# Attention scores in blocks of 32 queries, with the odd batches' tokens kept halves exchanged

## What was changed

Each score call of 64 queries becomes two of 32 queries: the batch's last 32 with all 64 keys, then its first 32 with its first 32 keys only (all keys in the first iteration). Each writes 32 partitions of PSUM. In odd batches the two halves of the 64 tokens are stored exchanged, from the load of x to the store of the output, so that four calls in a row write four different quarters of the partitions. The cos, sin and mask tables get a second, exchanged copy, made on VectorE at the start; x, the output and some small weights move in three DMAs where one or two were.

```diff
+        tables = sb(outer, "tables", [P, 3, 2, T])
+        cos, sin, causal = (tables[:, k, :, :].rearrange("p b t -> p (b t)") for k in range(3))
...
+        T2 = T // 2
+        LAYOUT = ((slice(0, T), slice(0, T)), (slice(T, T + T2), slice(T + T2, P)),
+                  (slice(T + T2, P), slice(T, T + T2)))
...
             for t in range(PAIRS):
-                sp.dma_start(resid[:, t, :], xt[:, t, :]).then_inc(x_tile_loaded[t], 16)
+                for rows, at in LAYOUT:
+                    sp.dma_start(resid[rows, t, :], xt[at, t, :]).then_inc(x_tile_loaded[t], 16)
...
             def store(t):
                 sp.wait_ge(x3_done, t + 1)
-                sp.dma_start(ot[t], final[:, t % 2, :]).then_inc(stored[t % 2], 16)
+                for rows, at in LAYOUT:
+                    sp.dma_start(ot[t][at, :], final[rows, t % 2, :]).then_inc(stored[t % 2], 16)
...
                 for h in range(2):
-                    for b in range(4 * h, 4 * h + 4):
+                    for r in range(2 * h, 2 * h + 2):
                         for j in range(2):
-                            col = (score_columns(b, j) % 8) * T
-                            for half in range(2):
-                                last = mm(ps[half * T:(half + 1) * T, BANK_SCORE + h, col:col + T],
-                                          q_rot[:, j, b, half, :], k_rot[:, b * T:(b + 1) * T],
-                                          start=True, stop=True)
+                            for late in (1, 0):
+                                for half in range(2):
+                                    for b in range(2):
+                                        at = late if b == 0 else 1 - late
+                                        keys = slice(0, T) if late or first else slice(at * T2, at * T2 + T2)
+                                        out_rows = slice(half * T + at * T2, half * T + at * T2 + T2)
+                                        col = (score_columns(2 * r + b, j) % 8) * T
+                                        tok = (2 * r + b) * T
+                                        last = mm(ps[out_rows, BANK_SCORE + h, col + keys.start:col + keys.stop],
+                                                  q_rot[:, j, 2 * r + b, half, at * T2:at * T2 + T2],
+                                                  k_rot[:, tok + keys.start:tok + keys.stop], start=True, stop=True)
                     last.then_inc(scored, 1)
...
             dve.wait_ge(const_loaded, 16)
+            natural = const[:, 0:3 * T].rearrange("p (k t) -> p k t", k=3)
+            v.tensor_copy(tables[:, :, 0, :], natural)
+            for at in range(2):
+                v.tensor_copy(tables[:, 0:2, 1, at * T2:at * T2 + T2], natural[:, 0:2, T2 - at * T2:T - at * T2])
+            v.tensor_copy(tables[:, 2, 1, :], natural[:, 2, :]).then_inc(tables_copied, 1)
+
+            dve.wait_ge(tables_copied, 1)
+            for q in range(4):
+                rows, value = slice(q * T2, q * T2 + T2), MASKED if q % 2 else 0.0
+                last = v.memset(tables[rows, 2, 1, (1 - q % 2) * T2:(2 - q % 2) * T2], value)
+            last.then_inc(tables_set, 1)
```

More of the change, by code:

```diff
@@ L80, in decoder_layer @@
         const = sb(outer, "const", [P, CONSTS])
-        cos, sin = const[:, COS:COS + T], const[:, SIN:SIN + T]
-        causal, ident = const[:, MASK:MASK + T], const[:, IDENT:IDENT + P]
+        ident = const[:, IDENT:IDENT + P]
+        tables = sb(outer, "tables", [P, 3, 2, T])
+        cos, sin, causal = (tables[:, k, :, :].rearrange("p b t -> p (b t)") for k in range(3))
         blocks = sb(outer, "blocks", [P, 4, P])
@@ L171, in decoder_layer @@
         wk_loaded, wqkv_loaded, wo_loaded = sem("wk_loaded"), sem("wqkv_loaded"), sem("wo_loaded")
+        tables_copied, tables_set = sem("tables_copied"), sem("tables_set")
         x_turned, x_high_done, x_low_done = sem("x_turned"), sem("x_high_done"), sem("x_low_done")
@@ L218, in decoder_layer @@
         ALL = G * CHUNKS
-        SMALL, BLOCKS, BIASES = 16 * 9, 16 * 8, 16 * 6
+        SMALL, BLOCKS, BIASES = 16 * 9, 16 * 10, 16 * 7
         def over_groups(iteration, finish):
@@ L253, in _ @@
             for c in range(1, CHUNKS):
-                sp.dma_start(resid[:, c * PAIRS:(c + 1) * PAIRS, :],
-                             xt[:, c * PAIRS:(c + 1) * PAIRS, :]).then_inc(x_loaded[c], 16)
+                for rows, at in LAYOUT:
+                    sp.dma_start(resid[rows, c * PAIRS:(c + 1) * PAIRS, :],
+                                 xt[at, c * PAIRS:(c + 1) * PAIRS, :]).then_inc(x_loaded[c], 16)
             sp.dma_start(bo_row, attn_bo.partition_broadcast(P)).then_inc(bo_loaded, 16)
@@ L270, in _ @@
                 sp.dma_start(bias_rows[:, k, :], bias.partition_broadcast(P)).then_inc(bias_loaded, 16)
[L271 to L274, removed]
+            for b in range(2):
+                sp.dma_start(bias_cols[b * T:(b + 1) * T, 0:1],
+                             x_bv.rearrange("(p o) -> p o", o=1)).then_inc(bias_loaded, 16)
+            for rows, at in LAYOUT:
+                sp.dma_start(bias_cols[rows, 1:2],
+                             x_bo[at.start % T:(at.stop - 1) % T + 1].rearrange("(p o) -> p o", o=1))\
+                    .then_inc(bias_loaded, 16)
             sp.wait_ge(biased, TILES)
-            for k, w in enumerate((x_wq, x_wk, x_wv, x_wo)):
+            for k, w in ((1, x_wk), (2, x_wv)):
                 for b in range(2):
                     sp.dma_start(blocks[b * T:(b + 1) * T, k, 0:T], w).then_inc(blocks_loaded, 16)
+            for rows, at in LAYOUT:
+                sp.dma_start(blocks[rows, 0, 0:T], x_wq[at.start % T:(at.stop - 1) % T + 1, :])\
+                    .then_inc(blocks_loaded, 16)
+            for rows, at in LAYOUT:
+                cols = slice(rows.start % T, (rows.stop - 1) % T + 1)
+                half = slice(0, T) if rows.start == 0 else slice(T, P)
+                sp.dma_start(blocks[half, 3, cols], x_wo[:, at.start % T:(at.stop - 1) % T + 1])\
+                    .then_inc(blocks_loaded, 16)
             load_wo(1)
@@ L312, in _ @@
             for s in stored:
-                sp.wait_ge(s, 16 * TILES // 2)
+                sp.wait_ge(s, 16 * len(LAYOUT) * TILES // 2)
         @block.tensor
@@ L323, in turn_x @@
                 if c:
-                    pe.wait_ge(x_loaded[c], 16)
+                    pe.wait_ge(x_loaded[c], 16 * len(LAYOUT))
                 for t in range(c * PAIRS, (c + 1) * PAIRS):
                     if c == 0:
-                        pe.wait_ge(x_tile_loaded[t], 16)
+                        pe.wait_ge(x_tile_loaded[t], 16 * len(LAYOUT))
                     if t >= 6:
@@ L790, in apply_last @@
                 if t >= 2:
-                    act.wait_ge(stored[t % 2], 16 * (t // 2))
+                    act.wait_ge(stored[t % 2], 16 * len(LAYOUT) * (t // 2))
                 act.wait_ge(offset_done[2], t + 1)
@@ L927, in times_cos @@
                 slot, bank = (c + j) % 2, BANK_PROJ + j % 2
+                if n == 0 and j == 0:
+                    dve.wait_ge(tables_set, 1)
                 dve.wait_ge(swap_done, ROPE_TILES * n + j + 1)
@@ L930, in times_cos @@
                     dve.wait_ge(rotated, ROPE_TILES * n + j - 1)
-                v.tensor_tensor(by_cos[:, slot, :].rearrange("p (b t) -> p b t", t=T),
-                                ps[:, bank, :].rearrange("p (b t) -> p b t", t=T),
-                                cos.unsqueeze(1).to_broadcast([P, 8, T]), ALU.mult).then_inc(cos_done, 1)
+                v.tensor_tensor(by_cos[:, slot, :].rearrange("p (b t) -> p b t", t=2 * T),
+                                ps[:, bank, :].rearrange("p (b t) -> p b t", t=2 * T),
+                                cos.unsqueeze(1).to_broadcast([P, 4, 2 * T]), ALU.mult).then_inc(cos_done, 1)
             def shift(m):
@@ L940, in shift @@
                         dve.wait_ge(pt_turned, 2 * m)
-                    v.tensor_tensor(prob[:, 8 * h:8 * h + 8, :],
-                                    ps[:, BANK_SCORE + h, :].rearrange("p (a s) -> p a s", s=T),
-                                    causal.unsqueeze(1).to_broadcast([P, 8, T]), ALU.add).then_inc(masked, 1)
+                    v.tensor_tensor(prob[:, 8 * h:8 * h + 8, :].rearrange("p (a b) s -> p a (b s)", b=2),
+                                    ps[:, BANK_SCORE + h, :].rearrange("p (a s) -> p a s", s=2 * T),
+                                    causal.unsqueeze(1).to_broadcast([P, 4, 2 * T]), ALU.add).then_inc(masked, 1)
                 for h in range(2):
@@ L1336, in rotate @@
                 part = swapped[:, slot, :].rearrange("p (b t) -> p b t", t=T)
-                gp.tensor_tensor(part, part, sin.unsqueeze(1).to_broadcast([P, 8, T]), ALU.mult)\
+                pairs = swapped[:, slot, :].rearrange("p (b t) -> p b t", t=2 * T)
+                if first and j == 0:
+                    pool.wait_ge(tables_set, 1)
```

(1 more changed line is left out.)

## What the kernel has to compute

```python
q = _apply_rope(q, cos, sin)
k = _apply_rope(k, cos, sin)
qg = q.reshape(B, G, rep, T, D)                      # B, T = 32, 64; G, rep, D = 8, 4, 128
scores = jnp.einsum('bgrtd,bgsd->bgrts', qg, k) * D ** (-0.5)
causal = jnp.tril(jnp.ones((T, T), dtype=bool))
scores = jnp.where(causal, scores, -jnp.inf)
probs = jax.nn.softmax(scores, axis=-1)
out = jnp.einsum('bgrts,bgsd->bgrtd', probs, v)
```

## Where the time went without the edit

| | |
|---|---|
| time, median of 3 | 1232.75 us (1228.98 to 1233.21) |
| profiled execution | 1226.57 us, span 1224.8 us |
| TensorE busy | 1191.7 us, 97% of the span, granted clock 0.994 |
| VectorE, GpSimd, ScalarE busy | 835.3, 647.1, 574.1 us |

### Its profile

One profiled execution on the slowest core, in us unless ns is written; L12 is line 12 of the kernel. 1 busy time (PEld: TensorE's weight loads), 2 busy tenths in 40 slices (PEclk: granted clock), 3 DMA queues, 4 the chain that ended last, 5 costly groups with the idle time before them and its releaser, 6 DMA issues.

```text
span 1224.8 us, 24764 instructions
## 1 busy us (share of the span) xinstructions
PE 1191.7 (97%) x9952; PEld 1000.1 (82%) x9952; DVE 835.3 (68%) x1389; ACT 574.1 (47%) x1010; POOL 647.1 (53%) x610
## 2 busy tenths in 40 slices
PE   7899999999999999999999999999999999999995
PEld 6788888888888888888888888888888888778774
DVE  5756766676656565766567666756566666999994
ACT  4444344444444444444444444444444444547774
POOL 5855743364546454464336444645455534238886
PEclk9999999999999999999999999999999999999998
DMA  6100010000100110001001010001001000201211
GB/s 237 54 2 1 9 65 20 1 33 3 53 1 1 35 52 1 1 35 53 1 1 36 1 52 1 1 36 53 1 1 35 1 1 1 83 28 55 70 49 52
DMA packets 12929, 37.18 MB, mean 30 GB/s; under 512 B 2784, under 2 KB 3424, under 8 KB 10896
## 3 DMA queue, kind: packets, MB, share of 16 engines
q1 hardware_dynamic: 12816, 35.61, 8.5%
HBM read 31.41 MB, written 4.19 MB: 29 GB/s over the span
## 4 chain that ended last, share of the span: by engine, by line
PE 83%; DVE 10%; issue 4%; POOL 1%; ACT 1%; DMA 0%; SPq 0%; DVEq 0%; POOLq 0%; ACTq 0%
PE ps L341 14%; PE ps L342 14%; PE ps L343 14%; PE ps L374 9%; PE ps L376 8%; PE ps L375 8%; PE ps L388 5%; PE ps L364 3%; PE ps L365 2%; PE ps L351 2%; DVE prob L951 1%; PE ps L432 1%; DVE row_max L947 1%; PE ps L331 1%; DVE resid L994 1%
## 5 line engine op out<-in xcount | busy, mean ns | idle before, releaser
L1337 POOL TENSOR_TENSOR swapped<-swapped,const 128x512 f32<-128x512 f32 x160 | 207.7, 1298 | 344.7 <-ACT swapped L673 340.9
L673 ACT ACTIVATE swapped<-ps 64x512 f32<-64x512 f32 x320 | 189.7, 593 | 380.5 <-PE ps L343 377.9
L341 PE MATMUL ps<-x_high,w_high 128*128 128x512 f32 x768 | 303.1, 395 | 2.8 <-DVE x_low L886 1.4
L342 PE MATMUL ps<-x_low,w_high 128*128 128x512 f32 x768 | 299.9, 391 | 0.0
L343 PE MATMUL ps<-x_high,w_low 128*128 128x512 f32 x768 | 299.8, 390 | 0.0
L931 DVE TENSOR_TENSOR by_cos<-ps,const 128x512 f32<-128x512 f32 x160 | 110.7, 692 | 245.0 <-ACT swapped L673 183.7
L374 PE MATMUL ps<-wo_high,o_high 128*128 128x512 f32 x512 | 203.9, 398 | 0.5
L376 PE MATMUL ps<-wo_high,o_low 128*128 128x512 f32 x512 | 199.6, 390 | 0.0
L375 PE MATMUL ps<-wo_low,o_high 128*128 128x512 f32 x512 | 199.4, 390 | 0.0
L1345 POOL TENSOR_TENSOR q_rot<-by_cos,swapped 128x512 f32<-128x512 f32 x128 | 167.7, 1310 | 12.1 <-DVE by_cos L931 2.6
L341 PEld LDWEIGHTS ps<-x_high,w_high 128*128 128x128 f32 x768 | 145.0, 189 | 32.7 <-DVE x_low L886 1.8
(11 more groups left out here) (114 smaller groups left out, 1728.4 us busy)
## 6 DMA issues: line engine op xcount, KB each, us to landing
stage<-in_wqkv SPq DMA_DIRECT2D x7, 1536.0 KB, 6.6
stage<-in_wo SPq DMA_DIRECT2D x8, 1024.0 KB, 4.9
ctx_t<-in_ctx SPq DMA_DIRECT2D x16, 256.0 KB, 2.7
out<-final SPq DMA_DIRECT2D x16, 256.0 KB, 2.6
resid<-in_x SPq DMA_DIRECT2D x3, 1024.0 KB, 12.7
stage<-in_wqkv SPq DMA_DIRECT2D x1, 1280.0 KB, 8.5
resid<-in_x SPq DMA_DIRECT2D x4, 256.0 KB, 4.5
raw_w<-in_f_w SPq DMA_DIRECT2D x1, 1024.0 KB
```

Of the source, the lines that this page charges most:

```text
L341: mm(acc, w_high[:, k, cols], x_high[:, k, tok], start=(k == 0), stop=False)
L342: mm(acc, w_high[:, k, cols], x_low[:, k, tok], start=False, stop=False)
L673: return nc.scalar.activation(dst, src, ACT.Copy)
L1337: gp.tensor_tensor(part, part, sin.unsqueeze(1).to_broadcast([P, 8, T]), ALU.mult)\
```

## Forecast, written ahead of the run

TensorE was taken as the bound, with 83% of the chain. A score gain of about 11 us, between 17 and 7, less about 1 us for DMA issues and tables, gave 1223 us, between 1213 and 1233.

## Timing with the edit

New time over old: 0.997, so close to no change.

The kernel after takes 1227.22 us in the median, against 1231.07 us for the kernel before in the same call: a ratio of 0.997 (95% interval 0.9957 to 0.9982), 3.9 us faster. About 10 us were predicted.

What follows compares the result with a forecast made beforehand.

Steps and rivals of the forecast that it cites:

- a score record costs its streamed columns within its tile, and four tiles work at once: Scores: about 55 to 59 ns per 64 streamed fp32 columns within a tile, divided by tiles working at once; 1.47 us an iteration.
- The sum: Scores: each tile has 16 records at about 59 ns and 16 at about 33 ns, 1.47 us an iteration.
- the spacing of records might be the limit at 13.9 ns: Scores: 13.9 ns was the shortest record spacing seen; at it an iteration takes 1.78 us and 7 us are left.
- the 17 us worked out: Scores: 0.5 us less an iteration, 32 times, if a record comes every 11.5 ns.
- a guess of 11: Scores: expected gain of about 11 us, between 17 us by tile price and 7 us at 13.9 ns spacing.
- time taken from the scores comes off the end: Whole kernel: TensorE bounds it with 83% of the chain, 1.3 us waited in 2,048 score matmuls, so score savings shorten it.
- the split DMAs and the tables cost about 1 us: First loads and last store: three DMA issues where one was, plus tables on VectorE during the weights wait; about 1 us.
- The rival: Scores: two narrow tiles at once take 2.94 us, 0.9 us more; kernel near 1262 us; slower by over 0.5% got 0.13.

## Afterwards

### Why the prediction was wrong: the scores paid as worked out, the start and VectorE took most of it back

The kernel after is 0.3% faster (ratio 0.997), where 10 us or 0.8% were predicted; the main cause of the gain is the masked keys left out of four evenly loaded column tiles, and the main cause of its smallness is that two things give back some 8 of the 15 us gained at the scores: loads of x cut into three DMAs (4.8 us at the start), and a wait for VectorE in 7 of the 32 iterations (3.5 us). A record below is one row of the trace, half of a score call.

- **That a score record costs its streamed columns within its tile, and four tiles work at once: right.** 1.47 us an iteration was worked out; the chain shows 1.53 us, from 2.02 us. The sum took 33 ns for a record of 32 streamed columns, which no row of the kernel before shows; the trace after gives 32 ns. With all keys streamed in the same four tiles the scores took 1.99 us in the timeline against 1.60 us, and the kernel 1235.1 us against 1229.8 us for the kernel before; with the keys left out but no batch exchanged, 1.92 us on the chain and no gain in the time. The Trainium skill, on "TensorEngine Tiling (Array Packing)", "Key Properties", says that tiles load weights and multiply independently of each other; the trace agrees, with a record every 10.9 ns in four tiles where one costs 32 or 56 ns within its tile.
- **That the spacing of records might be the limit at 13.9 ns, which took the 17 us worked out down to a guess of 11: wrong.** The records came every 10.9 ns. The 13.9 ns read from the second stage was four tiles busy with 64 columns each, which all keys in four tiles gave again (13.9 ns), and no floor. This step was too low by about 4 us.
- **That time taken from the scores comes off the end: wrong in 7 of 30 intervals.** TensorE was read as the bound all through, from its 83% of the chain; that 10% of the same chain lay on VectorE, 1% each on the softmax's row maximum and its subtraction, was passed over. Behind the last chunk of a head group TensorE's weight loads waited for VectorE already before (33.05 us an interval instead of 32.68), for `o_low`, the low part of the attention output, so shorter scores only made TensorE wait there longer: its matmuls 4.0 us in all, from none. VectorE is late because its subtractions of the row maximum, both inputs in SBUF, take 3.1 us instead of 1.3 us while GpSimd splits weights for the next head group (`w_low`), and end 0.5 us after these splits do. With the splits held back until that `o_low` was done, they took 1.29 us, the interval was 32.20 us like the others, the older wait gone too, and the kernel took 0.9913 of the time of the kernel before, where the change alone took 0.997. The Trainium skill, on "SBUF — State Buffer", "Who interferes with whom", says that a VectorE instruction with two SBUF inputs contends with a GpSimd instruction that reads SBUF; the trace agrees, and the mask's addition, which reads PSUM and one SBUF input, keeps its 0.69 us beside the same splits.
- **That the split DMAs and the tables cost about 1 us: the term was mis-sized.** It is 4.8 us at the start and 0.85 us at the end. With the DMAs split and nothing else changed, the kernel before went from 1229.8 to 1237.1 us, so the tables need no part in it. They cost twice: 8 more issues of about half a microsecond delay the first tiles and put what follows them on the queue, the weights and the later chunks, 4.6 us later; and the later chunks, in parts of 64 and 32 rows, move at 221 GB/s where the whole loads move at 390 GB/s, the DMA engines showing busy in both (windows below). Split for the first tiles alone, the second chunk of x was used 2.3 us late, 1.35 us of it because the first chunk's own transposes ended later; split for the later chunks alone, 1.8 us. The two runs' times rose by 1.0 and 2.0 us only, so how the kinds share the whole cost stays open. The Trainium skill, on "SBUF — State Buffer", "Door 1: The DMA port swizzle", gives a transfer to 32 or 64 partitions half the ports and about 218 GB/s; the trace agrees, with 221.
- **The rival, that only two narrow tiles work at once and the time is 1262 us:** the 1.53 us rule it out.
- **Luck:** the two misses point opposite ways. Had the scores been put at the 15 us they gained, 14 us would have been forecast instead of 10, farther from the 3.9 us measured.

Windows of 5 us in which the later chunks of x move, before and after (columns: length, TensorE busy and records, granted clock, DMA share, GB/s):

```profile
12.00:17.00 5.00, 5.00 (x23) 1.00 1.05 390
```

```profile
15.00:20.00 5.00, 2.99 (x8) 1.00 1.07 221
```

Some 2 us stay without a cause: two gaps of 0.52 and 0.81 us in which TensorE stood among the scores, and a third interval that got shorter by 0.14 us only; no run tests them. All runs with 128 score records an iteration show a few such intervals, those with 64 none.

### What to carry to other kernels

In these runs narrow matmuls cost what the fullest tile streams, columns times records, and not their sum, and they are best priced so: leaving columns out pays only where all tiles get lighter, here through the exchange. When the bounding engine is made faster in one stage, look for the intervals that are already longer than the others, and for who is waited for there; a faster engine only waits sooner. A change of layout that cuts a load into parts of the partitions paid twice here, in issues and in rate, and at the start of a kernel there may be nothing to hide it behind.

### What was not expected of the hardware

Loads in parts of 64 and 32 rows kept the DMA share at 1.07 and moved 221 GB/s, against 390 GB/s whole. VectorE's subtraction with both inputs in SBUF took 1.6 us instead of 0.68 us beside GpSimd, while the mask's addition just before it, which reads PSUM, kept its 0.69 us. And records on four narrow tiles can follow each other after 10.9 ns.
